# A routed feed-forward kernel: state transposes and gate logits in one product with [identity | gate weights]

## The diff under test

For the first six phases the 128x128 transposes of the state's blocks and the 8-column gate products are replaced. A tile `ident_wg` holds the identity and, beside it, the gate weights of the next round in two split parts. Each 128 tokens of the state take two products with it, one of the high and one of the low part, both adding into 136 PSUM columns: 128 of the row and 8 of the logits. Two such token tiles (a pair) share one PSUM bank and one copy by ScalarE of 272 columns, into rows that are 141 instead of 133 values wide. VectorE's gate step reads the logits from these rows. GpSimd puts the weights of the round in place once a round. Several small tiles are laid into the `ema` tile or shared to make room. In the last phase the transposes of block 1, the additions and the indirect writes of the first three blocks stand one to three steps earlier in the queues.

```diff
-RW = 133
-ID_COL = 128
-GATE_COL = 129
+LOGITS = 2 * E
+XL = P + LOGITS
+ID_COL = XL
+GATE_COL = XL + 1
+RW = XL + 1 + E
+PAIR_TILES = 2
 SORTED = {
-    "P": (42, 44, 51, 53), "P copy": (46, 48, 53, 57), "P split": (44, 46, 49, 55),
-    "P logits": (46, 51, 54, 57), "I": (46, 52, 55, 59), "I copy": (49, 55, 59, 62),
-    "A": 39, "A add": 41, "gates": (7, 8, 8, 10), "tanh": 13, ...
+    "P": (42, 44, 51, 53), "P split": (44, 46, 49, 55), "R": (47, 48, 50, 51, 54, 55, 57, 58),
+    "R copy": (50, 51, 53, 54, 57, 58, 60, 61), "I": (46, 52, 56, 59), "I copy": (49, 55, 59, 62),
+    "A": 39, "A add": 41, "gates": (8, 9, 9, 11), "tanh": 13, ...
 DENSE_PHASE = {
-    "P": (22, 35, 54, 64),
-    "P copy": (25, 40, 57, 67), "P split": (23, 36, 53, 68), "P logits": (26, 37, 57, 69),
-    "I": (55, 61, 59, 63), "I copy": (59, 64, 62, 66), ... "sorted G": 57, "sorted G copy": 60,
+    "P split": (23, 36, 53, 68),
+    "R": (26, 27, 37, 39, 57, 58, 69, 70), "R copy": (29, 30, 40, 42, 60, 61, 72, 73), "pick weights": 20,
+    "I": (55, 61, 59, 63), "I copy": (58, 64, 62, 66), ... "sorted G": 60, "sorted G copy": 63,
 LAST_PHASE = {
-    "P": (38, 41, 47), "P add": (41, 44, 50), "finish": (42, 45, 51), "idents": 1,
+    "P": (38, 40, 47), "P add": (39, 41, 49), "finish": (40, 42, 50), "idents": 1,
...
+        ident_wg = sb("ident_wg", [P, XL], F32R)
...
+            def pick_weights(r):
+                if r == 1:
+                    pool.tensor_copy(ident_wg[:, 0:P], ident[:])
+                else:
+                    pool.wait_ge(spare_full, T_TURN["R", 2 * r - 3, NT // PAIR_TILES - 1] + 1)
+                pool.tensor_copy(ident_wg[:, P:XL], wg_split[:, r].rearrange("p s e -> p (s e)").bitcast(F32)
+                                 ).then_inc(picked_wg, 1)
...
-                    dst = rows[g][:, tiles_of(b), 0:H]
-                    src = spare[:].rearrange("p (t h) -> p t h", h=H)
+                    tiles = tiles_at(name)
+                    dst = rows[g][:, tiles[0]:tiles[-1] + 1, 0:XL]
+                    src = spare[:, 0:len(tiles) * XL].rearrange("p (t w) -> p t w", w=XL)
...
-                    misc_written("gates", n)
+                    if key[0] == "N":
+                        misc_written("gates", n)
+                        by_hi, by_lo = (logit_ps[g][:, here, k, :] for k in range(2))
+                    else:
+                        dve.wait_ge(spare_free, T_TURN["R", key[1], NT // PAIR_TILES - 1] + 1)
+                        by_hi, by_lo = (rows[g][:, here, P + k * E:P + (k + 1) * E] for k in range(2))
...
+            def rows_and_logits(name):
+                p, k = name[1:]
+                g, r = PHASES[p]
+                pe.wait_ge(cur_ready, S_TURN["P", p, k * PAIR_TILES // TILES] + 1)
+                pe.wait_ge(picked_wg, r + 1)
+                for i, t in enumerate(tiles_at(name)):
+                    here = slice(t * P, (t + 1) * P)
+                    dst = spare[:, i * XL:(i + 1) * XL]
+                    pe.matmul(dst, cur_hi[g][:, here], ident_wg[:], start=True, stop=False)
+                    ins = pe.matmul(dst, cur_lo[g][:, here], ident_wg[:], start=False, stop=True)
+                ins.then_inc(spare_full, 1)
```

More of the change, by code:

```diff
@@ L123 @@
 SORTED = {
-    "P": (42, 44, 51, 53), "P copy": (46, 48, 53, 57), "P split": (44, 46, 49, 55),
-    "P logits": (46, 51, 54, 57), "I": (46, 52, 55, 59), "I copy": (49, 55, 59, 62),
+    "P": (42, 44, 51, 53), "P split": (44, 46, 49, 55), "R": (47, 48, 50, 51, 54, 55, 57, 58),
+    "R copy": (50, 51, 53, 54, 57, 58, 60, 61), "I": (46, 52, 56, 59), "I copy": (49, 55, 59, 62),
     "I split": (47, 56, 59, 63), "G": 49, "G copy": 52, "ema": (22, 25, 27, 30, 34, 36), "ema tanh": 36,
-    "A": 39, "A add": 41, "gates": (7, 8, 8, 10), "tanh": 13, "weights": 15, "count": 16, "ranks": 15,
+    "A": 39, "A add": 41, "gates": (8, 9, 9, 11), "tanh": 13, "weights": 15, "count": 16, "ranks": 15,
     "places": (17, 18), "pairs": (22, 22), "order": 21, "pick": 27, "jobs": 31, "table": 35,
@@ L134 @@
     "first gates": ((0, 0, 1, 1), (9, 9, 10, 10), (27, 28, 29, 29)), "first tanh": (3, 12, 31),
[3 rows of a table removed]
-    "sorted G copy": 60, "gates": (24, 24, 26, 27), "tanh": 28, "weights": 28, "count": 28, "ranks": 27,
+    "first weights": (3, 11, 30), "G": (4, 12, 30, 38), "G copy": (6, 14, 34, 42), "P split": (23, 36, 53, 68),
+    "R": (26, 27, 37, 39, 57, 58, 69, 70), "R copy": (29, 30, 40, 42, 60, 61, 72, 73), "pick weights": 20,
+    "I": (55, 61, 59, 63), "I copy": (58, 64, 62, 66), "I split": (59, 63, 63, 67), "sorted G": 60,
+    "sorted G copy": 63, "gates": (24, 24, 26, 27), "tanh": 28, "weights": 28, "count": 28, "ranks": 27,
     "places": (31, 32), "pairs": (43, 45), "order": 46, "pick": 49, "jobs": 49, "table": 52,
@@ L168 @@
     for _b in range(NB):
-        T_AT["P", _p, _b] = ph(_p, steps_of(_p)["P"][_b])
         T_AT["I", _p + 1, _b] = ph(_p, steps_of(_p)["I"][_b])
@@ L173 @@
         if _p in FINAL_PHASES:
+            T_AT["P", _p, _b] = ph(_p, SORTED["P"][_b])
             ADD_AT["P", _p, _b] = ph(_p, BEFORE_LAST["P add"][_b])
         else:
-            COPY_AT["P", _p, _b] = ph(_p, steps_of(_p)["P copy"][_b])
             S_AT["P", _p, _b] = ph(_p, steps_of(_p)["P split"][_b])
-            L_AT["P", _p, _b] = ph(_p, steps_of(_p)["P logits"][_b])
+            for _k in range(_b * TILES // PAIR_TILES, (_b + 1) * TILES // PAIR_TILES):
+                T_AT["R", _p, _k] = ph(_p, steps_of(_p)["R"][_k])
+                COPY_AT["R", _p, _k] = ph(_p, steps_of(_p)["R copy"][_k])
     T_AT["G", _p + 1, 0] = ph(_p, steps_of(_p)["sorted G" if _p == 0 else "G"])
@@ L239 @@
 MISC = [(place, "logits", name) for name, place in L_AT.items()]
-MISC += [(gate.parts[0] - 1.5, "gates", n) for n, gate in enumerate(GATES)]
+MISC += [(gate.parts[0] - 1.5, "gates", n) for n, gate in enumerate(GATES) if gate.key[0] == "N"]
 for _p in SORT_GATE:
@@ L254 @@
 assert all(MISC.index(("logits", gate.key[:-1] + (gate.key[-1] + k,))) < MISC.index(("gates", n))
-           for n, gate in enumerate(GATES) for k in range(gate.nb))
+           for n, gate in enumerate(GATES) if gate.key[0] == "N" for k in range(gate.nb))
 JC = {"hi": (0, 18), "lo": (18, 36), "coef": (36, 54), "unit": (54, 57), "number": (57, 62)}
@@ L313, in ema_and_routed_ffn_kernel @@
         wg_split = sb("wg_split", [P, R, 2, E], F32R)
+        ident_wg = sb("ident_wg", [P, XL], F32R)
         bg_bc = sb("bg_bc", [P, R, E])
-        side = sb("side", [P, P])
+        ema = sb("ema", [P, T])
+        side = ema[:, 2 * P:3 * P]
         cols = sb("cols", [P, ROWS])
@@ L329, in ema_and_routed_ffn_kernel @@
         below = sb("below", [P, NT, E])
-        below_sel = sb("below_sel", [P, NT, E])
+        below_sel = rank
         gap = sb("gap", [P, NT])
@@ L337, in ema_and_routed_ffn_kernel @@
         so_far = sb("so_far", [P, CLASSES, NT], BF16)
-        restart = sb("restart", [P, CLASSES, NT])
+        restart = sb("restart", [P, CLASSES, NT], BF16)
         before_m = sb("before_m", [P, P], BF16)
@@ L353, in ema_and_routed_ffn_kernel @@
         number_m = sb("number_m", [BHE, BHE], BF16)
-        number_f = sb("number_f", [BHE, BHE])
+        number_f = ema[0:BHE, 3 * P:3 * P + BHE]
         in_a = sb("in_a", [BHE, 3, CLASSES])
@@ L364, in ema_and_routed_ffn_kernel @@
         lower = sb("lower", [P, E, E])
-        mv = sb("mv", [P, B * TILES, 2])
-        rstd = sb("rstd", [P, B * TILES])
-        minus_mean = sb("minus_mean", [P, B * TILES])
+        mv = ema[:, 0:2 * B * TILES].rearrange("p (t k) -> p t k", k=2)
+        rstd = ema[:, 2 * B * TILES:3 * B * TILES]
+        minus_mean = ema[:, 3 * B * TILES:4 * B * TILES]
         ema_in = sb("ema_in", [P, 4, N])
@@ L376, in ema_and_routed_ffn_kernel @@
         zeros = weighted[0:1, TR - 1, 0:HALF]
-        ema = sb("ema", [P, T])
         pre = sb("pre", [P, T])
@@ L434, in ema_and_routed_ffn_kernel @@
         wg_ready = sem("wg_ready")
+        picked_wg = sem("picked_wg")
         ema_tanh = sem("ema_tanh")
@@ L527, in tiles_at @@
                 return range((NB - 1) * TILES + name[2] * TILES // 2, (NB - 1) * TILES + (name[2] + 1) * TILES // 2)
+            if name[0] == "R":
+                return range(name[2] * PAIR_TILES, (name[2] + 1) * PAIR_TILES)
             return range(name[2] * TILES, (name[2] + 1) * TILES)
@@ L703, in row_parts @@
                 pool.iota(ident_i[g][:], pattern=[[P, NT]], base=g * GT, channel_multiplier=1).then_inc(row_consts, 1)
-                pool.memset(rows[g][:, :, GATE_COL:RW], 0.0).then_inc(row_consts, 1)
+                pool.memset(rows[g][:, :, P:RW], 0.0).then_inc(row_consts, 1)
                 pool.wait_ge(row_consts, 3 * g + 2)
@@ L840, in scatter @@
                     else:
-                        pool.wait_ge(spare_free, T_TURN["P", p - 2, NB - 1] + 1)
+                        pool.wait_ge(spare_free, T_TURN["R", p - 2, NT // PAIR_TILES - 1] + 1)
```

(14 more changed lines are left out.)

## The computation

```python
xn = _layernorm(x, axis=-1)
x = x + ema_branch(xn) + ffn_branch(xn)
# ffn_branch, R = 4 rounds, E = 4 experts, H = 128, F = 512
for r in range(R):
    logits = flat @ Wg[r] + bg[r]
    vals, idx = jax.lax.top_k(logits, TOPK)          # TOPK = 2
    w = jax.nn.softmax(vals, axis=-1)
    cw = jnp.sum(jax.nn.one_hot(idx, E) * w[..., None], axis=1)
    hmid = gelu(einsum('nh,ehf->enf', flat, W1) + b1[:, None, :])
    y = einsum('enf,efh->enh', hmid, W2) + b2[:, None, :]
    cur = cur + einsum('ne,enh->nh', cw, y)
```

## Where the time went without the edit

| what | value |
|---|---|
| median of three runs | 647.61 us |
| the profiled execution | 652.24 us, its span 650.5 us |
| TensorE products busy | 599.3 us (92%) |
| ScalarE busy | 508.4 us (78%) |
| VectorE busy | 472.8 us (73%) |
| GpSimd busy | 393.7 us (61%) |
| DMA, mean rate | 224 GB/s |
| TensorE busy from 140 to 220 us, from 380 to 460 us | 77.76 us, 78.00 us of 80 |

### Its profile

The page is one execution under the profiler, slowest core; times in us unless marked ns, Lnnn a source line. Parts: engine busy times, 40 slices in busy tenths (PEclk is TensorE's granted clock), DMA queues, the critical chain, the costliest instruction groups (busy, mean ns, idle before and its releaser), DMA issues.

```text
span 650.5 us, 11133 instructions
## 1 busy us (share of the span) xinstructions
PE 599.3 (92%) x3284; PEld 497.7 (77%) x3284; DVE 472.8 (73%) x1080; ACT 508.4 (78%) x982; POOL 393.7 (61%) x400
## 2 busy tenths in 40 slices
PE   8899998989999999999999999999999969998691
PEld 8578886867878887888878887888788758687480
DVE  6997865779957997578865985688757766675381
ACT  5898787868887888888977888788888668787580
POOL 5666577443875478535874387447843564877265
PEclk9999999989999999999999999999999989999696
DMA  8310044746967598678965797668766768889631
GB/s 236 92 50 17 12 123 133 237 162 238 338 241 241 223 339 296 208 255 301 348 227 206 291 327 246 226 253 325 289 216 255 299 225 271 233 280 329 245 87 37
DMA packets 64793, 145.65 MB, mean 224 GB/s; under 512 B 8615, under 2 KB 33886, under 8 KB 60254
## 3 DMA queue, kind: packets, MB, share of 16 engines
q1 hardware_dynamic: 56836, 134.12, 58.6%
q0 software_dynamic: 7424, 10.56, 6.2%
q10 hardware_dynamic: 474, 0.28, 0.2%
HBM read 36.11 MB, written 12.09 MB: 74 GB/s over the span
## 4 chain that ended last, share of the span: by engine, by line
PE 52%; POOL 20%; DVE 15%; issue 9%; another core or an unknown queue 2%; POOLq 1%; ACT 1%; DVEq 0%; ACTq 0%
POOL sorted_rows L842 11%; PE y L1566 8%; PE z L1546 7%; PE y L1567 7%; PE y L1568 7%; PE z L1552 7%; PE z L1549 7%; DVE h_lo L1365 5%; POOL state L828 5%; PE spare L1468 4%; POOL out_dram L863 3%; PE misc L1490 2%; DVE weighted L1286 2%; PE misc L1489 1%
## 5 line engine op out<-in xcount | busy, mean ns | idle before, releaser
L1365 DVE TENSOR_TENSOR h_lo<-z,h_hi 128x512 fp32r<-128x512 f32 (+1 forms) x432 | 251.0, 593 | 88.0 <-ACT h_hi L1010 68.1
L1007 ACT ACTIVATE z<-z,w_job 128x512 f32<-128x512 f32 (+1 forms) x368 | 213.3, 580 | 77.5 <-PE z L1552 57.9
L1010 ACT CAST h_hi<-z 128x512 fp32r<-128x512 f32 (+1 forms) x432 | 222.0, 514 | 13.7
L828 POOL TENSOR_TENSOR state<-state,weighted 128x512 f32<-128x512 f32 (+1 forms) x90 | 104.1, 1157 | 102.7 <-DVE weighted L1286 101.7
L1566 PE MATMUL y<-h_hi,w_job 128*128 128x512 f32 (+1 forms) x368 | 133.4, 363 | 18.2 <-DVE h_lo L1365 12.8
L842 POOL DMA_INDIRECT sorted_rows<-rows,position_i x112 | 123.1, 1099 | 36.4 <-issue 20.3
L1546 PE MATMUL z<-cur_hi,w_job 128*128 128x512 f32 (+2 forms) x368 | 137.9, 375 | 0.3 <-issue 0.3
L1567 PE MATMUL y<-h_lo,w_job 128*128 128x512 f32 (+1 forms) x368 | 129.3, 351 | 0.0
L1549 PE MATMUL z<-cur_lo,w_job 128*128 128x512 f32 (+2 forms) x368 | 129.2, 351 | 0.0
L1552 PE MATMUL z<-cur_hi,w_job 128*128 128x512 f32 (+2 forms) x368 | 129.1, 351 | 0.0
L1568 PE MATMUL y<-h_hi,w_job 128*128 128x512 f32 (+1 forms) x368 | 128.9, 350 | 0.0
(11 more groups left out here) (168 smaller groups left out, 775.0 us busy)
## 6 DMA issues: line engine op xcount, KB each, us to landing
w_job<-w_all SPq DMA_DIRECT2D x35, 1026.5 KB
w_job<-w_all SPq DMA_DIRECT2D x57, 514.5 KB
w_job<-w_all SPq DMA_DIRECT2D x57, 512.0 KB
gate_bc<-gate_rows SPq DMA_DIRECT2D x71, 256.0 KB
rows<-sorted_rows SPq DMA_DIRECT2D x28, 266.0 KB, 3.1
gate_bc<-gate_rows SPq DMA_DIRECT2D x37, 128.0 KB
x_tok<-in_L_attn_x_dram SPq DMA_DIRECT2D x8, 256.0 KB, 5.6
out_dram<-x_tok SPq DMA_DIRECT2D x8, 256.0 KB, 6.1
```

Source lines behind the costliest of these rows:

```text
L828: pool.tensor_tensor(state[job.g][:, cols_at], before, weighted[:, j % TR, 0:job.n], ALU.add).then_inc(added, 1)
L1007: nc.scalar.activation(zs, zs, ACT.Gelu_apprx_tanh, bias=bias).then_inc(gelu_done, 1)
L1010: nc.scalar.copy(h_hi[:, s % ZR, 0:job.n], zs).then_inc(hi_act, 1)
L1365: dve.tensor_tensor(h_lo[:, s % ZR, 0:job.n], zs, hs.bitcast(F32), ALU.subtract).then_inc(lo_done, 1)
```

## Forecast, written ahead of the run

The prediction took TensorE to bound the kernel where the change acts. 647.6 us minus 8 for the products, minus 1 at the end, plus 1.5 for new waits gave about 640 (640.3 us predicted), range 635.5 to 650.

## On the chip

Slower: a run takes 0.67% more time than it did.

The changed kernel takes 653.87 us (median of 25 runs, 651.04 to 656.23) and the kernel before 649.81 us in the same series (25 runs, 646.51 to 652.87). The ratio is 1.0067, with a 95% interval of 1.0052 to 1.0083: it is slower, by about 4.4 us; 7 us less had been forecast.

A forecast was written before the change was run, and what follows sets the result against it.

The forecast's parts named there:

- Rate of the 136-column products: TensorE, six of eight phases: 136-column products take about 0.11 to 0.12 us, a block about 1.0 instead of 1.34, freeing 8 us.
- Its premise: TensorE bounds the kernel where the change acts: its busy share is about 97% from 140 to 600 us.
- The rival it named: Narrow fp32r products stream at quarter rate: 0.24 us each, 24 blocks add 13 us, near 660 us; slower overall: 0.24.
- The allowance of 1.5 us for new waits: Doubled copies out of PSUM, VectorE's gate step waiting for ScalarE's copy, products waiting for GpSimd's split: 1.5 us added.
- The wait that the prediction did name: VectorE's gate step waits for a copy that ScalarE makes one step later; part of the 1.5 us added.
- The end: the 1 us: Last phase: GpSimd's first output write moves up one or two steps, the last half block still limits it; 1 us gained.

## Looking back

### Why the prediction was wrong

**Rate of the 136-column products: right.** The prediction took a block from 1.34 us to about 1.0 us and the saving to 8 us. Measured are 0.90 us a block and 10.6 us. Its premise holds as well: TensorE's products fill 96% of the time from 140 to 600 us (it read about 97%). The rival it named, a quarter of the rate and a kernel near 660 us, did not occur: the starts stand 0.11 us apart. With the merged products taken apart again at the same place the kernel took 1.42% more than before instead of 0.67% more, which is 4.9 us.

**The allowance of 1.5 us for new waits: the step that failed.** Against its saving the prediction set more copies out of PSUM, a wait of VectorE's gate step for ScalarE's row copy and a wait for GpSimd's split, and gave them 1.5 us together, read from no row. It gave no price to the gate step's new place in VectorE's queue. In the trace TensorE stands still 9.7 us before one product, that of step 10 in phases 1 to 6, where it had stood 0.15 us. That alone gives back 9.6 of the 10.6 us; counted from start to start, as the products were, it is 10.4 us.

**The cause: a collision that one step in the queue made.** The gate step moved from steps 7, 8, 8, 10 to 8, 9, 9, 11, to let the copies finish. Its comparisons so came right behind the combine of step 9, which releases GpSimd's addition to the state. One comparison of 0.42 us takes 1.52 us beside that addition, and the low part that TensorE needs next comes 1.1 us late. Two runs show it from both sides. With that addition held until the comparisons were over, and nothing else changed, the comparison took 0.42 us again, the stall was gone in four phases and 1.1 us shorter in the other two, and the kernel took 646.0 us, 0.41% less than before (ratio 0.9959, 0.9925 to 0.9992), where the change had cost 0.67%. With the gate step moved by one step in the otherwise untouched kernel before, it took 662.4 us against 653.2 us on that chip (1.0129, 1.0084 to 1.0173). The collision is 6.6 of the 9.7 us of stall: 3.1 us stayed in phases 1 and 2 with the addition held. About 1.4 us of these two stalls go with the wait for the row copy (see below); the rest was not taken apart.

The Trainium skill, in SBUF — State Buffer, section "SBUF: two separate sides", states that VectorE and GpSimd share a port pair as an exclusive lock: of a VectorE operation with two SBUF inputs and a GpSimd operation that reads SBUF, the one that starts first has the pair for its whole instruction, and the other is blocked. The trace agrees: the comparison that began inside the addition ended 0.28 us behind it, and the addition, which began during the comparison before, took 1.53 instead of 1.28 us.

**The wait that the prediction did name costs much less.** VectorE waits 8.0 us in six phases for the row copy. With the gate step taking in only 14 of 16 token tiles that wait was gone, yet 8.0 of the 9.7 us of stall remained, 1.0 us in each of phases 3 to 6 and 1.4 us less in phases 1 and 2 together: the combine in between waits for TensorE anyway. The time came out perhaps 2 us lower (ratio to before 1.0031, 0.9998 to 1.0063), which is not clear of noise.

**The end: the 1 us was not seen in the times.** The prediction gave 1 us to the earlier output writes and said that the last half block would still limit them. It does: set beside a changed kernel with the last phase's old places, the first write came 3.3 us earlier, then GpSimd stood idle 2.7 us for the last half block, and the last write came 0.65 us earlier. With the last phase's old places the ratio to before was 1.0025 (0.9992 to 1.0057), not above the changed kernel's.

**What stays open.** The profiled executions differ by 1.6 us in span: TensorE's busy time falls by 8.0 us (599.3 to 591.3 us), and its idle time grows by 9.8 us (all gaps over 0.15 us, 40.4 to 50.2 us). Busy time falls by less than the 10.6 us of the products because other products take longer. A part of that is TensorE's clock, which was granted at 0.50 from 147.9 to 154.7 us, the lower of its two levels, from the last microsecond of the 3.02 us stall of phase 1 on:

```profile
148.84 0.80 PE L1607 MATMUL y<-h_hi,w_job 128*128 128x512 f32 x1 [3.02 <-DVE h_lo L1390]
149.43 0.63 PE L1608 MATMUL y<-h_lo,w_job 128*128 128x512 f32 x1
149.86 0.63 PE L1609 MATMUL y<-h_hi,w_job 128*128 128x512 f32 x1
```

Against the same products before, that stretch costs 2.3 us; the kernel before has one of 3.4 us of its own at 133.0 us. Such stretches move from run to run, and among the runs of the changed kernel the one of 651.0 us had a mean clock of 0.981 and the one of 656.0 us 0.971. The medians differ by 4.1 us and not by 1.6; no run took the rest apart from the stalls.

### What to carry to other kernels

When a change moves small VectorE operations in a fixed queue, look at which GpSimd operation their new neighbour releases; here one step turned 0.42 us into 1.52 us, six times. Work saved on the busiest engine is kept only if the hand-over it waits for keeps its slack: measure the stall before its next dependent product, not the busy time. And a wait that grows on a helper engine can cost little while something behind it waits for the busy engine anyway: here 8.0 us of it were worth 1.7 us of stall. When waits are compared between two profiles, sum them over all releasers of the same instruction; the name can change where the wait does not.

### What the runs showed of the hardware

- Products with 128x128 fp32r weights, a new set for each, stand 0.11 us apart at 8 columns and at 136 columns alike, and 0.118 us at 256: between 8 and 136 columns it is not the columns that set the pace. The Trainium skill, TensorE: Matmul & The Clock Gate, section "LDWEIGHTS (loading the stationary operand)", puts a weight load at its columns divided by 1.2, in ns; for 128 columns that makes an estimate of 107 ns. The distances of 0.11 us agree with it, though the record of a load itself lasts 0.19 us.
- A VectorE operation with one input from PSUM was not stretched beside GpSimd. In the kernel before, 81 of VectorE's low parts of 512 columns began inside a tensor operation of GpSimd, and none took over 0.70 us; with GpSimd idle they took the same (median 0.69 us either way). Small operations with both inputs in SBUF took 0.71 to 1.53 us instead of 0.22 to 0.42 us. The cast of a state block, with a single input in SBUF, was stretched too: 0.93 to 1.39 us instead of 0.41 to 0.43 us, eight times in the kernel before. A reduction, also with a single input in SBUF, was not: 0.22 us beside GpSimd and without it.
- The granted clock fell to 0.50 around the stall before step 10 of phase 1 in four profiles (stalls of 2.06, 2.35, 2.53 and 3.02 us), and not in three others (1.34, 1.90 and 3.01 us). The two of 3.01 and 3.02 us differ, so the length of a stall alone does not tell. Products of 512 columns stood 0.43 us apart instead of 0.23 us while it was low.
